# The second feed-forward pass without GpSimd: one block of h split by ScalarE, one by VectorE, one multiplied in 32 bits

### Which function is being tuned?

```python
def _bitlinear(x, W, b):
    Wb = _binarize_weights_groupwise(W)          # signs
    y = jnp.einsum('btc,oc->bto', x, Wb) + b
    return _quantize_activations_groupwise(y)    # y * 128 / (max|y| of 3 images + eps), clipped to 128 - eps
h = _bitlinear(x, W1, b1)                        # 96 -> 384
h = jax.nn.gelu(h, approximate=False)
out = _bitlinear(h, W2, b2)                      # 384 -> 96
```

### What does the change do?

Of the three blocks of `h`, block 0 gets its upper half from VectorE (a clip), block 1 from ScalarE (a second Gelu straight out of PSUM into 16 bits), and VectorE makes both lower halves. Block 2 is clipped in place and multiplied in 32 bits, by a 32-bit copy of its signs. `h` gets three buffers and GpSimd has no part.

```diff
--- before.py
+++ after.py
@@ -945,8 +945,7 @@
 
     SECOND, BIAS = 2, 2
     RINGH = 3
-
-    POOL_PART = MT * TOKENS * 10 // 32
+    HALVED = MT - 1
     with nc.cleanup_on_exit(), ExitStack() as ctx:
         sb = lambda name, shape, dt=F32: ctx.enter_context(nc.sbuf_tensor(name, shape, dt))
         sem = nc.alloc_semaphore
@@ -954,8 +953,9 @@
         wide = sb("f2_wide", [128, OWN])
         scale = sb("f2_scale", [128, OWN])
         bias = sb("f2_bias", [C, 1])
-        h = sb("f2_h", [128, 2, MT, TOKENS])
-        h_hi, h_lo = (sb(f"f2_{n}", [128, RINGH, MT, TOKENS], F16) for n in ("h_hi", "h_lo"))
+        h = sb("f2_h", [128, RINGH, MT, TOKENS])
+        h_hi, h_lo = (sb(f"f2_{n}", [128, RINGH, HALVED, TOKENS], F16) for n in ("h_hi", "h_lo"))
+        w2_last = sb("f2_w2_last", [128, C])
         y_other = sb("f2_y_other", [C, 2, TOKENS])
         most = sb("f2_most", [C, FTILES])
         most_all = sb("f2_most_all", [C, OWN])
@@ -964,8 +964,8 @@
         spread_ones = sb("f2_spread_ones", [OWN, C])
         y1 = ps("f2_y1", [128, 2, MT, 512])
         y2 = ps("f2_y2", [C, 2, 512])
-        made, active, hi_made, lo_made, pool_clipped, pool_lo_made, through, biased, reduced, scaled, folded, folds_turned, spread, set_up, bias_loaded = (
-            sem(f"f2_{n}") for n in ("made", "active", "hi_made", "lo_made", "pool_clipped", "pool_lo_made", "through", "biased", "reduced", "scaled", "folded",
+        made, active, hi_active, hi_made, lo_made, clipped, through, biased, reduced, scaled, folded, folds_turned, spread, set_up, bias_loaded = (
+            sem(f"f2_{n}") for n in ("made", "active", "hi_active", "hi_made", "lo_made", "clipped", "through", "biased", "reduced", "scaled", "folded",
                                      "folds_turned", "spread", "set_up", "bias_loaded"))
         block = ctx.enter_context(nc.Block())
 
@@ -985,6 +985,7 @@
         def _(pe):
             def first(t):
                 before(pe, active, t - 1)
+                before(pe, hi_active, t - 1)
                 for m in range(MT):
                     w = w1_sign[:, m * 128:(m + 1) * 128]
                     pe.matmul(y1[:, t % 2, m, 0:TOKENS], w[0:BIASED], t_hi[0:BIASED, t, :], start=True, stop=False)
@@ -993,18 +994,18 @@
 
             def second(t):
                 pe.wait_ge(lo_made, t + 1)
-                pe.wait_ge(pool_lo_made, t + 1)
                 before(pe, biased, t - 1)
-                for m in range(MT):
+                for m in range(HALVED):
                     pe.matmul(y2[:, t % 2, 0:TOKENS], w2_sign[:, m, :], h_hi[:, t % RINGH, m, :], start=(m == 0), stop=False)
-                    mm = pe.matmul(y2[:, t % 2, 0:TOKENS], w2_sign[:, m, :], h_lo[:, t % RINGH, m, :], start=False, stop=(m == MT - 1))
-                mm.then_inc(through, 1)
-
+                    pe.matmul(y2[:, t % 2, 0:TOKENS], w2_sign[:, m, :], h_lo[:, t % RINGH, m, :], start=False, stop=False)
+                pe.wait_ge(clipped, t + 1)
+                pe.matmul(y2[:, t % 2, 0:TOKENS], w2_last[:], h[:, t % RINGH, HALVED, :], start=False, stop=True).then_inc(through, 1)
+
+            pe.wait_ge(set_up, 2)
             staggered(FTILES, [(first, 0), (second, SECOND)])
             pe.wait_ge(folded, 1)
             pe.transpose(y2[0:OWN, 0, 0:C], most_all[:], ident[0:C, 0:C]).then_inc(folds_turned, 1)
             pe.wait_ge(folded, 3)
-            pe.wait_ge(set_up, 1)
             pe.matmul(y2[:, 1, 0:OWN], spread_ones[:], tops[:], start=True, stop=True).then_inc(spread, 1)
 
         @block.scalar
@@ -1012,9 +1013,9 @@
             def activate(t):
                 g = t // (GB * BTILES)
                 act.wait_ge(made, t + 1)
-                before(act, lo_made, t - 1)
-                before(act, pool_lo_made, t - 1)
-                act.activation(h[:, t % 2], y1[:, t % 2, :, 0:TOKENS], ACT.Gelu, scale=scale[:, g:g + 1]).then_inc(active, 1)
+                before(act, through, t - RINGH + 1)
+                act.activation(h[:, t % RINGH], y1[:, t % 2, :, 0:TOKENS], ACT.Gelu, scale=scale[:, g:g + 1]).then_inc(active, 1)
+                act.activation(h_hi[:, t % RINGH, 1, :], y1[:, t % 2, 1, 0:TOKENS], ACT.Gelu, scale=scale[:, g:g + 1]).then_inc(hi_active, 1)
 
             def add_bias(t):
                 act.wait_ge(through, t + 1)
@@ -1028,17 +1029,17 @@
 
         @block.vector
         def _(dve):
-            own = lambda x, r: x[:, r].rearrange("p m n -> p (m n)")[:, POOL_PART:]
-
             def clip(t):
 
                 dve.wait_ge(active, t + 1)
                 before(dve, through, t - RINGH + 1)
-                dve.tensor_scalar(h_hi[:, t % RINGH], h[:, t % 2], QMAX, None, ALU.min).then_inc(hi_made, 1)
+                dve.tensor_scalar(h_hi[:, t % RINGH, 0, :], h[:, t % RINGH, 0, :], QMAX, None, ALU.min).then_inc(hi_made, 1)
+                dve.tensor_scalar(h[:, t % RINGH, HALVED, :], h[:, t % RINGH, HALVED, :], QMAX, None, ALU.min).then_inc(clipped, 1)
 
             def rest(t):
                 dve.wait_ge(hi_made, t + 1)
-                dve.scalar_tensor_tensor(own(h_lo, t % RINGH), own(h, t % 2), QMAX, own(h_hi, t % RINGH),
+                dve.wait_ge(hi_active, t + 1)
+                dve.scalar_tensor_tensor(h_lo[:, t % RINGH], h[:, t % RINGH, 0:HALVED, :], QMAX, h_hi[:, t % RINGH],
                                          ALU.min, ALU.subtract).then_inc(lo_made, 1)
 
             def largest(t):
@@ -1048,6 +1049,7 @@
 
 
             dve.memset(spread_ones[:], 1.0).then_inc(set_up, 1)
+            dve.tensor_copy(w2_last[:], w2_sign[:, HALVED, :]).then_inc(set_up, 1)
             dve.tensor_scalar(wide[:], gamma[:], QEPS, None, ALU.add).then_inc(scaled, 1)
             dve.wait_ge(scaled, 1)
             dve.reciprocal(scale[:], wide[:]).then_inc(scaled, 1)
@@ -1064,15 +1066,6 @@
             dve.wait_ge(spread, 1)
             dve.tensor_copy(gamma2[:], y2[:, 1, 0:OWN]).then_inc(folded, 1)
             dve.wait_ge(folded, 4)
-
-        @block.gpsimd
-        def _(pool):
-            own = lambda x, r: x[:, r].rearrange("p m n -> p (m n)")[:, 0:POOL_PART]
-            for t in range(FTILES):
-                pool.wait_ge(hi_made, t + 1)
-                pool.tensor_scalar(own(h, t % 2), own(h, t % 2), QMAX, None, ALU.min).then_inc(pool_clipped, 1)
-                pool.wait_ge(pool_clipped, t + 1)
-                pool.tensor_tensor(own(h_lo, t % RINGH), own(h, t % 2), own(h_hi, t % RINGH), ALU.subtract).then_inc(pool_lo_made, 1)
 
 
 def ffn_join(nc, x2, y_own, gamma2, in_group, clear):
```

### What does the profiler show before the change?

The page is one execution under the profiler, slowest core; times in us unless marked ns, Lnnn a source line. Parts: engine busy times, 40 slices in busy tenths (PEclk is TensorE's granted clock), DMA queues, the critical chain, the costliest instruction groups (busy, mean ns, idle before and its releaser), DMA issues. The chain is left out here.

```text
span 1829.5 us, 35485 instructions; the slowest of 8 cores (1801.4 to 1829.5 us)
## 1 busy us (share of the span) xinstructions
PE 1560.8 (85%) x13050; PEld 1062.9 (58%) x13050; DVE 1317.0 (72%) x2484; ACT 1019.0 (56%) x1483; POOL 711.1 (39%) x794
## 2 busy tenths in 40 slices
PE   7749998899999999999688676638888886789998
PEld 3327776676777777777455233316666664656665
DVE  5975765577666666666489666668888786758887
ACT  3434544454555555555355354428777775557776
POOL 6630221221222222222386688824444444313333
PEclk9879999999999999999899788869888888569999
DMA  8789999999999999999200000000000000012221
GB/s 285 212 221 215 219 215 224 190 230 225 238 234 226 234 239 229 231 215 222 62 1 1 0 1 0 0 1 2 2 2 2 3 2 2 2 29 67 67 67 40
DMA packets 150205, 212.95 MB, mean 116 GB/s; under 512 B 63892, under 2 KB 112728, under 8 KB 149906
## 3 DMA queue, kind: packets, MB, share of 16 engines
q1 hardware_dynamic: 120632, 116.16, 26.5%
q10 hardware_dynamic: 29402, 94.53, 22.8%
HBM read 180.32 MB, written 3.80 MB: 101 GB/s over the span
## 5 line engine op out<-in xcount | busy, mean ns | idle before, releaser
L487 PE MATMUL p_large<-tile_x,p_matrices 128*128 128x240 f16 (+5 forms) x1440 | 426.2, 296 | 22.0 <-DMA tile_x<-p_pix_x 22.0
L488 PE MATMUL p_large<-tile_x,p_matrices 128*128 128x240 f16 (+5 forms) x1440 | 425.9, 296 | 0.0
L489 PE MATMUL p_large<-tile_x,p_matrices 128*128 128x240 f16 (+5 forms) x1440 | 425.6, 296 | 0.0
L467 POOL TENSOR_TENSOR x<-x,p_small_part 128x336 f32<-128x336 f32 x48 | 43.8, 913 | 598.5 <-ACT p_small_part L584 552.6
L543 ACT ACTIVATE p_matrices<-taps 128x1920 f16<-128x1920 f16 x96 | 172.3, 1795 | 35.9 <-issue 35.8
L487 PEld LDWEIGHTS p_large<-tile_x,p_matrices 128*128 128x128 f16 x1440 | 145.4, 101 | 71.3 <-issue 23.9
L1699 POOL TENSOR_TENSOR a_p_lo<-a_p_f,a_p_hi 128x384 f16<-128x384 f32 x128 | 114.1, 912 | 166.8 <-ACT a_p_f L1566 166.0
L489 PEld LDWEIGHTS p_large<-tile_x,p_matrices 128*128 128x128 f16 x1440 | 141.3, 98 | 49.3 <-issue 1.6
L488 PEld LDWEIGHTS p_large<-tile_x,p_matrices 128*128 128x128 f16 x1440 | 141.3, 98 | 48.5 <-issue 1.0
L620 DVE BATCH_NORM_STATS2 p_part<-p_y 128x6 f32<-128x448 f32 x96 | 60.2, 627 | 145.5 <-PE p_means L528 87.6
L2150 DVE TENSOR_TENSOR m_h_lo<-m_h,m_h_hi 128x1176 f16<-128x1176 f32 x64 | 129.0, 2016 | 32.5 <-ACT m_h_hi L2140 32.5
(11 more groups left out here) (346 smaller groups left out, 4300.7 us busy)
## 6 DMA issues: line engine op xcount, KB each, us to landing
taps<-lines ACTq DMA_DIRECT2D x186, 480.0 KB, 9.3
p_x_in<-in_x_pix SPq DMA_DIRECT2D x24, 896.0 KB, 8.4
x_c<-in_x_pix SPq DMA_DIRECT2D x48, 448.0 KB, 11.0
small_taps<-small_lines SPq DMA_DIRECT2D x48, 416.0 KB, 9.1
tile_x<-p_pix_x SPq DMA_DIRECT2D x288, 56.0 KB
m_gates<-gates SPq DMA_DIRECT2D x16, 588.0 KB, 4.2
x<-in_x_rev SPq DMA_DIRECT2D x12, 672.0 KB, 10.8
p_y_rows<-p_y SPq DMA_DIRECT2D x288, 21.0 KB
```

The lines of the kernel that those rows point to most:

```text
L487: pe.matmul(out, t_hi, hi, start=first, stop=False)
L488: pe.matmul(out, t_hi, lo, start=False, stop=False)
L489: return pe.matmul(out, t_lo, hi, start=False, stop=last)
```

### How fast was the old version?

| | |
|---|---|
| median of 3 runs | 1843.14 us (1832.16 to 1997.81) |
| the profiled execution | 1831.23 us; span of its slowest core 1829.5 us |
| spans of the 8 cores | 1801.4 to 1829.5 us |
| busy share: TensorE, VectorE, ScalarE, GpSimd | 85%, 72%, 56%, 39% |
| first and last start of the Gelu of `ffn_second` | 1018.1 and 1181.2 us, 42 tiles |
| that stage from 1094 to 1134 us | TensorE busy 29.09 of 40 us, granted clock 0.84 |
| granted clock in five stretches of the stage | 0.80, 0.93, 0.84, 0.90, 0.80 |

### Faster or slower?

Faster: a run takes 3.4% less time than it did.

The changed kernel is faster: the ratio of its runs to those of the kernel before is 0.9663, 95% interval [0.9602, 0.9724]. From 1832.23 us (the median of before, now over five runs) that is about 1770 us. The profiled execution took 1794.50 us: cores 2 and 3 came to this stage at 1032 us, the other six at 986 to 1011 us, and such disturbed runs are left out of the ratio.

What follows compares the result with a forecast made beforehand. GpSimd was taken to bound the old stage at 3.98 us a tile, TensorE the new one at 2.9. The saving of 41 x (3.98 - 2.9) = 44 us, plus about 2 us in the tail, led to 1796 us, range 1776 to 1815.

Steps and rivals of the forecast that it cites:

- GpSimd sets the old pace: Second feed-forward pass: GpSimd's clip of 2.25 us and subtraction of 1.27 us set the 3.98 us a tile.
- The rival: Same stage: two h buffers held ScalarE; a third alone would give 2.6 to 3.0 us a tile; no chance given.
- The new pace of 2.9 us: Changed second feed-forward stage: TensorE needs 2.8 to 3.2 us a tile at the granted clock, say 2.9.
- The sum for TensorE: Per tile at full clock: ten half-precision matmuls 1.9 us, the 32-bit one about 0.75 us, together 2.65 us.
- The stretch: TensorE's 2.65 us a tile lengthened to 2.8 to 3.2 us by the stage's granted clock of 0.8 to 0.95.
- The remaining terms: Old stage's pace of 3.98 us a tile, and about 2 us saved in the tail without GpSimd.
- The danger that I named: Denser TensorE at the lower clock: about 5.3 us a tile, kernel near 1895 us; chance of over 2% slower 0.04.
- The base: Whole kernel before the change: 1843.14 us, the median of three runs, from which the forecast saving was taken.
- ScalarE and TensorE nearly tied: Changed stage, per tile: ScalarE's three instructions 2.64 us, TensorE 2.65 us at full clock.

### Why was the prediction wrong: the mechanism held, the new pace and the base were mis-sized?

The main cause of the measured outcome is that GpSimd no longer works in the loop. The old kernel with VectorE in its place for all of the lower halves, and nothing else changed, took 0.9754 [0.9685, 0.9823] of the old time; the pace of its stage fell from 3.95 to 2.73 us a tile and the stage from 196.0 to 145.0 us. The whole change reaches 2.66 us and 139.3 us. So 51 of the 56.7 us come with GpSimd's leaving alone (by the kernel's times about 45 of 62 us), and about 6 with the rest of the change. The second Gelu carries none of those 6: without it the stage took 139.6 us. What is left is the third buffer and the 32-bit block, which no run took apart; that it is the block is argued, as with GpSimd gone VectorE had become the limit (busy 80.00 of 80 us) and the block takes work from it, until TensorE is the limit.

**GpSimd sets the old pace, by its own 3.5 us a tile.** Right in the main. The rival, that two buffers of `h` held ScalarE, is ruled out: with a third buffer alone the ratio was 1.0027 [0.9994, 1.0061], and on the core looked at even the fastest three Gelus in a row took 3.58 us a tile, where that rival asked for 3.0 or less. But GpSimd was not full: 3.52 us is not yet the 3.95 measured, and with the third buffer alone the pace was 3.99 us with GpSimd busy 130 of 150 us on that core. It is the longest part of a loop that the other engines lengthen. The timeline of before, core 7, shows how the rest arises:

```profile
1100.33 1.25 POOL L1073 TENSOR_SCALAR f_h<-f_h 128x420 f32<-128x420 f32 x1
...
1100.47 1.38 ACT L1017 ACTIVATE f_h<-f_y,f_scale 128x1344 f32<-128x1344 f32 x1 [2.42 <-POOL f_h_lo L1075]
...
1101.66 0.98 POOL L1075 TENSOR_TENSOR f_h_lo<-f_h,f_h_hi 128x420 f16<-128x420 f32 x1
...
1101.89 1.47 DVE L1037 TENSOR_SCALAR f_h_hi<-f_h 128x1344 f16<-128x1344 f32 x1 [2.37 <-ACT f_h L1017]
...
1102.95 1.38 ACT L1017 ACTIVATE f_h<-f_y,f_scale 128x1344 f32<-128x1344 f32 x1 [0.52 <-PE f_y L991]
...
1103.45 3.35 POOL L1073 TENSOR_SCALAR f_h<-f_h 128x420 f32<-128x420 f32 x1 [0.80 <-DVE f_h_hi L1037]
...
1103.81 1.10 DVE L1041 SCALAR_TENSOR_TENSOR f_h_lo<-f_h,f_h_hi 128x924 f16<-128x924 f32 x1
...
1104.84 0.84 DVE L1037 TENSOR_SCALAR f_h_hi<-f_h 128x1344 f16<-128x1344 f32 x1
...
1108.18 0.58 PE L999 MATMUL f_y<-f_h_hi,w_sign 128*96 128x448 f16 x1 [2.98 <-DVE f_h_lo L1041]
...
1108.19 1.38 ACT L1017 ACTIVATE f_h<-f_y,f_scale 128x1344 f32<-128x1344 f32 x1 [3.34 <-POOL f_h_lo L1075]
...
1108.55 0.58 PE L1000 MATMUL f_y<-f_h_lo,w_sign 128*96 128x448 f16 x1
```

Two Gelus start 2.48 us apart, the third 5.24 us later, after GpSimd: 7.72 us for two tiles, 3.86 each, while TensorE is at full clock. In that pair GpSimd is idle for 0.80 us, which its busy sum leaves out. TensorE then stands for 2.98 us, and its next matmuls run at half clock (0.37 us from one start to the next in place of 0.19); such stretches bring the mean to 3.95. An estimate of the clock's part in the old stage is therefore 41 x (3.95 - 3.86), about 4 us.

**The new pace of 2.9 us.** This is the step that failed. The sum for TensorE was right to the hundredth: 2.65 us forecast, 2.66 measured, 0.75 of it the 32-bit matmul, as derived from attention's 32-bit matmuls. It was then stretched to 2.9 by the old stage's clock of 0.8 to 0.95. (The stretch itself was not worked out well: 2.65 / 0.8 is 3.3, not the 3.2 given as its upper end, and no stretch of the old stage that was read had more than 0.93.) That clock belonged to the old waits, in which TensorE stood for 1.8 to 3.0 us again and again; in the new stage, once it has filled, it has no such waits, and the granted clock was 1.00 on all eight cores. Over 41 tiles the stretch is 41 x (2.9 - 2.66) = 10 us too few saved: 46 us were forecast, 56.7 came. The remaining terms nearly cancel: the old pace of 3.98 us was core 7's, the median of the cores 3.95, which takes 1 us off, and from the last Gelu's start to attention the time fell by 3.8 us (30.4 to 26.6) where 2 were forecast. The danger that I named, a denser TensorE at the lower clock level, has the wrong sign here: the denser stage has the higher clock.

**The base.** The 46 us were taken from 1843.14 us, the median of three runs. Two more runs put it at 1832.23 us, so 11 us of the forecast time was in the start, not in the change. The ratio puts the changed kernel at about 1770 us, just under the range of 1776 to 1815 that was given; shifted by either error alone, that range would have held it. 1832 less the stage's 57 is 1775; the 5 us between are inside the interval and are not explained further.

**ScalarE and TensorE nearly tied.** Not so: records of one engine overlap. ScalarE's three instructions are 2.64 us long but take only 2.30 us when nothing holds them, as the changed kernel showed with block 2 multiplied once in 16 bits, its lower half left out (pace 2.30 us). Likewise VectorE in the old kernel without GpSimd: 0.85 + 1.55 + 0.61 = 3.0 us of records went by in 2.73. The second Gelu was not needed for the pace: with the upper half of block 1 made by VectorE the stage took 139.6 us against 139.3.

### What carries over to other kernels?

Don't stretch a new TensorE sum by the granted clock of the old stage: first see which waits lowered that clock, and whether the change removes them. Price a saturated engine by the distance between starts, not by the sum of record lengths. And a buffer that only makes the bursts longer can give some or all of its gain back through longer breaks of TensorE: look at what the engine does after the break.

### What did the runs show of the hardware that was not expected?

- In the kernel before, GpSimd's clip of 420 elements took 1.25 us while VectorE stood still and 3.35 us while VectorE's subtraction and clip ran beside it (the rows of 1100.33 and 1103.45 us above). On core 7 it took 1.25 us in the 17 tiles where VectorE ran nothing beside it and 2.18 to 3.35 in the other 25. About a third of GpSimd's 3.5 us a tile was this: by its fastest records, 1.25 + 0.98, it would need 2.23 (an estimate). The Trainium skill, GPSIMD Engine Reference, section 8 (Key points), has the two share their SBUF interfaces, with contention when VectorE's instruction has two SBUF inputs or works in a mode that uses both ports; the trace agrees, 1.25 against 3.35 us. It works the other way too, but not with every instruction: VectorE's clip of 1344 took 0.85 us with GpSimd out of the stage, 1.47 where it started behind a subtraction of GpSimd that was running (the rows of 1101.66 and 1101.89 us), and 0.84 beside GpSimd's clip (1104.84 us).
- With VectorE doing GpSimd's part the granted clock was 1.00, TensorE issuing 2.28 us of work in every 2.73; with only a third buffer added it was 0.80 on one core, where TensorE stood for up to 3.66 us between bursts. After a break of 3.66 us there the matmuls started 0.37 us apart in place of 0.19 (in one case they came back at the full clock). The Trainium skill, TensorE: Matmul & The Clock Gate, section "What's actually happening", has a half and a full clock, chosen by how busy TensorE has been of late; the trace agrees, in these two distances.
- A 32-bit matmul of 448 columns holds TensorE for 0.75 us, four times the 0.19 of a 16-bit one, and it did so on eight cores at once without a lower clock.
